# Another order of the same stages on the five engine queues of an attention and expert kernel

### Which function is being tuned?

```python
xn = layernorm(x)                                   # x (64, 256, 256), ctx (64, 120, 256)
K, V = ctx @ Wk.T + bk, ctx @ Wv.T + bv             # 16 heads of 16
Qp = xn @ Wq.T + bq
off = Qp @ Woff.T + boff                            # 5 keys per query and head
loc = mod(arange(-3, 2) + off + arange(256)[:, None], sign_lens)
ix = ((loc / 119 * 2 - 1 + 1) * 120 - 1) / 2
i0 = floor(ix); dx = ix - i0
sk = 0.5 * ((1 - dx) * K[i0] + dx * K[i0 + 1])      # 0 outside of the keys
sv = 0.5 * ((1 - dx) * V[i0] + dx * V[i0 + 1])
x = x + softmax(Qp . sk / 4) @ sv @ Wo.T + bo
m = layernorm(x)                                    # 8 experts, top 2
x = x + sum_e top2(softmax(m @ Wr.T + br))[e] * (m @ We[e].T + be[e])
```

### Which lines change?

The numbers in `PLAN` and in all eight tables of `DIFFER` are others; no other line changes. The diff is cut to some of its lines.

```diff
 PLAN = {
...
-    "fetch": (-0.25, 6.25, 6.25, 7, 7, 7, 8.5, 12.5, 14.5, 16.25, 16.5, 22.75),
-    "times_q": (7.25, 9.75, 13), "load": -40, "store_ix": -1, "positions": 8.25, "head_weights": 47,
-    "load_stream": 54.5, "store": 127.5, "score": (24.5, 24.5, 24.75, 26.25), "soft_top": 27.75, "soft_less": 29.25,
-    "weights": (37.5, 39.25, 40.25, 41.75, 43.5, 45.75, 47, 47.5, 49.5, 50.25),
...
+    "fetch": (0.75, 6.5, 9.5, 10.75, 11.5, 11.75, 13.25, 15.75, 16.5, 17.25, 17.25, 19.75),
+    "times_q": (14, 14.25, 17), "load": -40, "store_ix": -2, "positions": 8.25, "head_weights": 40.5, "load_stream": 50,
+    "store": 141.5, "score": (23.5, 25.25, 25.75, 26.5), "soft_top": 24.5, "soft_less": 30.25, "exponentials": 28,
+    "prob_mid": 30.25, "prob_low": 34.5, "weights": (37.75, 39, 40, 42.5, 43.25, 46.5, 47.5, 48.5, 49, 50.5),
...
 DIFFER = {
     0: {
-        "setup_spread": (-41.75, -33.5, -30.25, -16.75, -11.25, -6.5, 0.5, 3), "load_first": -45.25,
-        "load_router": -57.5, "load_experts": (-55, -33.25, -29, -8.25), "load_tables": -19.25, "setup_parts": -40.5,
-        "setup_keep": -58, "setup_positions": -53.75, "setup_positions_out": -57.5, "setup_queries": -34.5,
-        "setup_queries_hi": -29.25, "setup_differences": -41.75, "setup_biases": -43.75,
-        "setup_experts": (-33.75, -25, -17, 11.75), "setup_experts_hi": (-26, -17.5, -13, 23.75),
-        "setup_experts_lo": (-37, 4.5, 9.75, 12.75), "norm_stats": -58.75, "norm": -54.75, "norm_apply": -56,
...
-        "keys_values": (-51, -11), "differences": -19.25, "queries": (-9.25, -6.5), "queries_out": (-25.75, -21.75),
...
-        "fetch": (-29, -27.5, -23, -21.5, -20.5, -16.5, -15.25, -9.75, -9.5, -9.25, -8.5, 6.25),
...
-        "times_q": (6.25, 9.25, 12.5), "store_ix": -45, "positions": -26.25, "head_weights": 31, "load_stream": 32,
-        "store": 99.25, "score": (21.75, 21.75, 21.75, 23.25), "soft_top": 21.5, "soft_less": 22.75,
...
-        "best": 68, "chosen": 68.75, "others": 69.25, "expert": (68.25, 68.25, 72, 72, 72, 77, 78.75, 80.5),
...
+        "setup_spread": (-11, -7.75, -2.5, -2.5, -2.25, 4.25, 13.25, 14.75), "load_first": -56, "load_router": -59.25,
+        "load_experts": (-42.75, -31.75, -14.5, -8.5), "load_tables": 13.75, "setup_parts": -44, "setup_keep": -46.5,
+        "setup_positions": -42.25, "setup_positions_out": -51.5, "setup_queries": -32.5, "setup_queries_hi": -11.25,
+        "setup_differences": -34.5, "setup_biases": -20, "setup_experts": (-30.75, -23.75, -5.75, -1.25),
+        "setup_experts_hi": (-45.5, -13.75, 0.5, 6.5), "setup_experts_lo": (-39.25, -37.25, -8.5, 11),
...
+        "context": -38.75, "context_out": -48, "keys_values": (-35, -32.75), "differences": -33,
+        "queries": (-21.5, -17.75), "queries_out": (-9.75, -6.5),
...
+        "fetch": (-12.75, -6.25, -6.25, -5.5, -4.5, -4, 0.75, 5, 6, 6, 11, 14),
...
+        "times_q": (3.25, 5.25, 5.75), "store_ix": -42, "positions": -12.25, "head_weights": 32.75,
+        "load_stream": 47.25, "store": 92.75, "score": (20.25, 20.5, 25, 25.25), "soft_top": 21, "soft_less": 22,
...
+        "expert": (69, 69.75, 72.5, 73.25, 73.5, 76.5, 78.75, 80.75),
...
     },
     1: {
...
-        "fetch": (-7, -6, -2.5, -1.25, 1, 2.75, 6.5, 8.75, 9.75, 10.5, 11.75, 16),
-        "load_stream": 31.75, "store": 99.75, "score": (22.5, 25, 25.5, 26), "soft_top": 28.5, "exponentials": 26.25,
+        "fetch": (-4.25, -0.5, 0.25, 1.5, 6.5, 6.75, 7.5, 8.75, 10.5, 12.5, 14.75, 17.75),
+        "store": 107.25, "score": (22.75, 24, 24.75, 27.25), "soft_top": 29.75, "exponentials": 26.5,
...
     6: {
...
-        "fetch": (7, 8.25, 8.5, 11.25, 14.5, 14.5, 14.75, 19.5, 20.75, 22, 22.5, 23.5),
-        "store": 105.75, "score": (23.75, 24, 24.25, 24.25), "soft_less": 27.75, "exponentials": 33.5,
-        "add_values": (39.75, 45.25, 42.25, 48.25, 52, 51, 59.75, 51.75), "fold": 59.75, "project": (55.25, 55.5),
-        "moe_transpose": 64.75, "mx_t_out": 70.25, "mx_split": 63.25, "mx_upper": 71.5, "mx_lower": 72.5,
-        "gate": 75, "expert": (73, 75.25, 79.25, 79.5, 82.5, 85.25, 86.25, 87.75),
+        "fetch": (9.5, 12.25, 13, 25.25, 29, 29.5, 34, 36.5, 37.75, 39.25, 42, 45.75),
+        "load_stream": 84.75, "store": 113.25, "score": (24.75, 24.75, 24.75, 25.5), "soft_top": 28.75,
+        "add_values": (45.5, 44, 45.75, 47.5, 57.25, 51.75, 60.5, 53.25), "fold": 60.5, "project": (56.25, 56.5),
+        "moe_transpose": 65.5, "mx_t_out": 69.25, "mx_split": 64, "mx_upper": 75.25, "mx_lower": 69.75, "router": 68.5,
+        "expert": (82.5, 85, 86.75, 87.5, 90.25, 90.25, 91.25, 92.5),
...
     7: {
...
-        "fetch": (11.25, 12.75, 17.5, 23, 24.25, 25.75, 28.25, 36.5, 36.75, 38.75, 39.5, 46.25),
-        "load_stream": 75.5, "store": 96.25, "score": (25.5, 26.25, 27.75, 28), "soft_top": 26.25, "soft_less": 28,
-        "add_values": (49.75, 45.75, 50.75, 46.75, 52.75, 52.25, 53.25, 54), "fold": 54.25, "project": (60.5, 61.75),
-        "moe_transpose": 68, "mx_t_out": 70.5, "mx_split": 67.75, "mx_upper": 76.75, "mx_lower": 79.5, "router": 72.25,
-        "expert": (73, 76.75, 84.5, 85.25, 86.75, 86.75, 95, 96.5),
+        "fetch": (31.75, 37.25, 42, 42.75, 47.5, 48.25, 49.5, 56.25, 57.25, 59.25, 59.25, 66),
+        "load_stream": 78, "store": 96.25, "score": (25.75, 27, 27.75, 27.75), "soft_top": 25, "soft_less": 26,
+        "add_values": (49.5, 45, 50, 47.25, 52.25, 51.25, 52.75, 54.25), "fold": 57.75, "project": (67.75, 68.5),
+        "moe_apply": 64.5, "moe_transpose": 72.75, "mx_t_out": 71.5, "mx_split": 66.5, "mx_upper": 77.5, "mx_lower": 87,
+        "gate": 90.25, "expert": (81.25, 88.25, 93.25, 93.5, 93.5, 95, 95.75, 99.25),
...
 }
```

More of the change, by code:

```diff
@@ L147 @@
 PLAN = {
[L148 to L152, removed]
@@ L165 @@
[L165 to L169, removed]
@@ new lines @@
+    "context_out": -6.5, "keys_values": (-8, -7.25), "differences": -3.25, "queries": (-1.25, -0.75),
+    "queries_out": (2, 2), "spread": (2, 4.75, 6.5, 8, 11.75, 13.5, 15, 18.75),
+    "bound": (3, 4, 5.5, 9.5, 11.5, 14.5, 17, 18.75),
+    "fetch": (0.75, 6.5, 9.5, 10.75, 11.5, 11.75, 13.25, 15.75, 16.5, 17.25, 17.25, 19.75),
+    "relu": (2.5, 4.25, 5, 5.5, 7.75, 8, 8.75, 8.75, 12.25, 13.75, 15.5, 18.5),
+    "cap": (4, 4.75, 5.25, 6.75, 8, 9.5, 10.25, 11.25, 14.25, 16.5, 18.5, 18.75),
+    "gather": (6, 7.25, 8, 10.5, 13, 16, 16.25, 17.25, 19.5, 19.5), "gather_out": (8.5, 16.25, 20),
@@ new lines @@
+    "add_values": (32.75, 41.75, 46, 46.25, 46.5, 50.5, 52.5, 53), "fold": 56.25, "project": (52.5, 54),
+    "residual": 48.5, "finish": 53.5, "moe_stats": 53.75, "moe_moments": 53.75, "moe_norm": 56.5, "moe_apply": 58.5,
+    "moe_transpose": 62.5, "mx_t_out": 66.5, "mx_split": 62.25, "mx_upper": 67, "mx_lower": 72.75, "router": 63.25,
+    "logits_add": 65.25, "logits_max": 65.25, "logits_less": 66.5, "moe_exponentials": 71.25, "moe_total": 67.25,
+    "moe_inverse": 67.75, "moe_weights": 69.75, "best": 70, "chosen": 67.75, "others": 70.25, "gate": 71.25,
@@ L171 @@
+    "expert": (70, 70.5, 74.25, 75.25, 75.25, 76.75, 79.5, 79.75),
+    "weigh_job": (71.25, 72, 78.25, 80.5, 75.25, 77.5, 78.5, 82), "add_parts": (78.75, 78.75), "add_experts": 89.75,
+    "key_out": (6, 8, 12, 14.5, 17.5, 19.5, 23),
 }
@@ L196 @@
[L196 to L200, removed]
@@ new lines @@
+        "times_q": (3.25, 5.25, 5.75), "store_ix": -42, "positions": -12.25, "head_weights": 32.75,
+        "load_stream": 47.25, "store": 92.75, "score": (20.25, 20.5, 25, 25.25), "soft_top": 21, "soft_less": 22,
+        "exponentials": 27, "soft_total": 22.75, "soft_inverse": 24.5, "soft_weights": 25, "prob_hi": 29,
+        "prob_rest": 30.25, "prob_low": 31, "weights": (34.25, 35.5, 37.5, 38.75, 40.25, 41.5, 43.5, 44.5, 46.25, 47.5),
+        "times_v": (35, 35.75, 39.5, 39.75, 43.5, 44.5, 46, 48, 48.25, 50),
@@ new lines @@
+        "add_values": (19.5, 21.25, 21.75, 24.25, 29, 36.25, 37.75, 37.75), "fold": 39, "project": (49, 49.25),
+        "residual": 37.5, "finish": 54.25, "moe_stats": 54.75, "moe_moments": 56, "moe_apply": 57.5,
+        "moe_transpose": 58.75, "mx_t_out": 59.75, "mx_lower": 59, "router": 60, "logits_add": 59.75,
+        "logits_max": 60.5, "logits_less": 63.75, "moe_exponentials": 64.5, "moe_total": 65, "moe_inverse": 66.25,
+        "moe_weights": 66.75, "best": 67.25, "chosen": 69, "others": 69.5, "gate": 70.75,
@@ new lines @@
+        "expert": (69, 69.75, 72.5, 73.25, 73.5, 76.5, 78.75, 80.75),
+        "weigh_job": (70.75, 71, 69.5, 72.25, 77.5, 78.5, 81.5, 81.75), "add_parts": (64, 65.25), "add_experts": 79.5,
+        "key_out": (5, 5.25, 7.75, 10, 14, 16.5, 17.75),
+    },
+    1: {
+        "norm_stats": -56.25, "norm": -56, "norm_apply": -29.25, "x_transpose": -29.25, "xn_t_out": -23,
+        "xn_split": -21, "xn_upper": -6.75, "xn_lower": -18.5, "position_start": -16, "position_turns": -14.25,
+        "position_modulo": -14.25, "position_below": -12.5, "position_wrap": -12.25, "position": -10.25,
```

(104 more changed lines are left out.)

203 lines of the change are left out of this document (52 added, 151 removed).

### What does the profiler show before the change?

The page is one execution under the profiler, slowest core; times in us unless marked ns, Lnnn a source line. Parts: engine busy times, 40 slices in busy tenths (PEclk is TensorE's granted clock), DMA queues, the critical chain, the costliest instruction groups (busy, mean ns, idle before and its releaser), DMA issues.

```text
span 413.2 us, 10283 instructions; the slowest of 8 cores (407.6 to 413.2 us)
## 1 busy us (share of the span) xinstructions
PE 351.0 (85%) x3054; PEld 223.2 (54%) x3054; DVE 331.1 (80%) x726; ACT 277.3 (67%) x384; POOL 201.2 (49%) x189
## 2 busy tenths in 40 slices
PE   2526867868878999999999999999999998979794
PEld 2314334534445556565666666666765565757563
DVE  2494786787888999999989889899798789997653
ACT  1127998999988989868869769888797831211110
POOL 2015044322853484458464745582639627655413
PEclk9975959999989999999999999999999999998979
DMA  7478788989994995686467726994675411200000
GB/s 171 125 210 224 214 252 183 262 204 260 217 225 137 198 239 169 161 231 188 113 197 190 199 79 178 197 216 157 176 208 168 105 39 32 60 0 26 2 25 26
DMA packets 29549, 64.69 MB, mean 157 GB/s; under 512 B 6965, under 2 KB 15957, under 8 KB 29495
## 3 DMA queue, kind: packets, MB, share of 16 engines
q1 hardware_dynamic: 28684, 64.01, 59.7%
q10 hardware_dynamic: 811, 0.02, 0.1%
HBM read 60.16 MB, written 2.49 MB: 152 GB/s over the span
## 4 chain that ended last, share of the span: by engine, by line
PE 50%; DVE 16%; issue 15%; ACT 10%; DMA 5%; ACTq 1%; DVEq 1%; POOL 1%; POOLq 0%; SPq 0%
PE expert_ps L1727 11%; PE gather_ps L1565 11%; PE spread_ps L1546 4%; PE misc L1606 4%; DMA clip_r<-units_ix 3%; ACT clip_r L905 3%; PE misc L1679 3%; PE misc L1587 3%; PE spread_ps L1727 3%; DVE clip_d L1083 2%; PE misc L1620 2%; ACT clip_r L911 2%; PE expert_ps L1722 2%; DVE prod_v L1233 2%; DMA boff_sb<-in_boff_col 2%
## 5 line engine op out<-in xcount | busy, mean ns | idle before, releaser
L905 ACT ACTIVATE clip_r<-clip_r,cons 128x1024 f32<-128x1024 f32 x96 | 108.5, 1144 | 5.6 <-DMA clip_r<-units_ix 5.6
L911 ACT ACTIVATE clip_r<-clip_r 128x1024 f32<-128x1024 f32 x96 | 99.5, 1054 | 1.7
L831 POOL TENSOR_TENSOR sum_v<-sum_v,prod_v 128x512 f32<-128x512 f32 x56 | 72.7, 1310 | 33.2 <-DVE prod_v L1233 32.8
L1083 DVE TENSOR_SCALAR clip_d<-spread_ps 128x1024 f32<-128x1024 f32 x64 | 77.8, 1216 | 9.2 <-PE spread_ps L1546 9.1
L1565 PE MATMUL gather_ps<-clip_r,dkv 128*32 128x256 f32 x768 | 58.9, 392 | 11.9 <-ACT clip_r L911 7.4
L823 POOL TENSOR_TENSOR gathered<-gathered,q_x 128x512 f32<-128x512 f32 x24 | 30.9, 1292 | 52.8 <-ACT gathered L922 52.8
L1727 PE MATMUL expert_ps<-we_hi,mx_lo 128*128 128x512 f32 x104 | 52.7, 507 | 0.0
L1546 PE MATMUL spread_ps<-pos,spread 128*128 128x256 bf16 x256 | 40.6, 283 | 7.2 <-DVE clip_d L1083 7.2
L1727 PE MATMUL expert_ps<-we_lo,mx_hi 128*128 128x512 f32 x104 | 42.5, 408 | 0.0
L1727 PE MATMUL expert_ps<-we_hi,mx_hi 128*128 128x512 f32 x104 | 42.4, 408 | 0.0
L1352 DVE SCALAR_TENSOR_TENSOR acc<-expert_ps,gate,acc 128x256 f32<-128x256 f32 x68 | 32.5, 481 | 12.0 <-PE expert_ps L1727 7.5
(11 more groups left out here) (148 smaller groups left out, 667.1 us busy)
## 6 DMA issues: line engine op xcount, KB each, us to landing
clip_r<-units_ix SPq DMA_DIRECT2D x96, 512.0 KB, 6.5
x_sb<-in_x SPq DMA_DIRECT2D x8, 256.0 KB, 6.8
gathered<-in_we SPq DMA_DIRECT2D x4, 512.0 KB, 7.0
stream<-in_x SPq DMA_DIRECT2D x8, 256.0 KB, 6.6
out<-stream SPq DMA_DIRECT2D x8, 256.0 KB, 2.3
ctx_sb<-in_ctx SPq DMA_DIRECT2D x8, 120.0 KB, 7.0
pr_part<-pr_parts SPq DMA_DIRECT2D x24, 40.0 KB, 2.8
wkv_sb<-in_wkv SPq DMA_DIRECT2D x1, 512.0 KB, 6.9
```

The lines of the kernel that those rows point to most:

```text
L831: nc.gpsimd.tensor_tensor(s, s, prod_v[:, (m - HP) % VB, :], ALU.add).then_inc(sum_v_done[m % HP], 1)
L905: nc.scalar.activation(clip_of(b, u), clip_of(b, u), ACT.Relu, bias=rowc(R_RAMP), scale=-1.0).then_inc(relu_done, 1)
L911: nc.scalar.activation(clip_of(b, u), clip_of(b, u), ACT.Relu, bias=1.0, scale=-1.0).then_inc(cap_done, 1)
L1083: nc.vector.tensor_scalar(clip_of(b, u), spread_ps[:, :], 0.0, 1.0, ALU.max, ALU.min).then_inc(bound_done, 1)
```

### What were the times without the change?

| | before |
|---|---|
| median of 3 runs | 414.26 us |
| the profiled execution | 414.81 us |
| its span, slowest of 8 cores | 413.2 us (407.6 to 413.2) |
| busy: TensorE | 351.0 us, 85% |
| busy: VectorE | 331.1 us, 80% |
| busy: ScalarE | 277.3 us, 67% |
| busy: GpSimd | 201.2 us, 49% |
| DMA queue of SyncE (q1) | 64.01 MB, 59.7% of 16 engines' span |

### Did it help?

Run time went down by 0.83%.

The new order takes 410.73 us in the median of 8 runs (408.49 to 413.32) against 414.14 us of the kernel before (8 runs, 412.62 to 415.84): 0.9917 of its time, 95% interval 0.9888 to 0.9945, so 3.4 us less. It was timed again later: 0.9905 (0.9867 to 0.9943).

What follows compares the result with a forecast made beforehand. It took TensorE as the limit in the middle, ScalarE from 50 to 150 us and the setup's order from 20 to 50 us. Sum: 414.3 - 2 - 2 + 1 = 411.3 us, 8 times in 10 between 403 and 420.

Steps and rivals of the forecast that it cites:

- The start: From 20 to 50 us no engine is full; moving setup_spread and batch 0's keys, values and queries wins 2 us.
- A third of ScalarE's idle time between 50 and 150 us: ScalarE limits there with 6.6 us idle, the most a new order can give back; a third, 2 us, was counted.
- The fourth load of expert weights: Its 512 KB go ahead of ten fetches of batch 0, 2.4 us, of which 1 us reaches the end as loss.
- The middle and the end left at nothing: From 200 us TensorE is nearly full, hardly 2 us winnable per stretch; middle and last batch's experts were put at no gain.
- SyncE's queue as the way to the other side: Stores ahead of fetches in this in-order queue delay ScalarE, then TensorE: about 421 us; chance of slower 0.31.

### Why was the prediction right, and where its steps were wrong?

The time (411.3 us forecast, 410.73 measured) and the direction were right. The sum that led there, 2 us from the start, 2 us from 50 to 150 us, 1 us given back and nothing from the rest, had the gain in the wrong place. That 3.0 us forecast and 3.4 us measured lie so close is luck.

**Main cause.** The new order keeps TensorE fuller once TensorE sets the pace, from about 200 us on. With the new order from 203 us on alone, the mean of the cores fell by 3.1 us (411.1 to 408.0) and the kernel took 0.9946 of the time; with it up to 200 us alone the kernel took 1.0064. About 1.1 of the 3.1 us come after 340 us, with the last batches' projections and experts, as the new order from 340 us on alone shows. From 200 to 250 us TensorE is busy for 49.18 to 49.24 us of 50 on every core of the new kernel (48.48 to 49.26 when it ran again), where it was for 47.76 to 48.70. In all five traces in which the new order held after 200 us, TensorE's work done grew by 3.6 to 5.2 us against the order of before, and by 0.0 and 0.2 us in the two where the old one did. The whole brings 5.5 to 6.1 us in the mean of the cores; the rest, some 3 us, no part brought by itself. Why isn't settled, and which engine's order carries the gain was not tested. In the traces the new kernel's second execution ends 6.5 us ahead of the kernel before and the two parts together 0.9 us; 3.3 of these 5.6 us are there at 200 us already, where the new kernel and the one that is new until 200 us still share their instructions.

**The start, 2 us forecast, nothing found.** The prediction took two setup_spread operations, 1.27 us, out of the path ahead of batch 0's queries. They went, and what the queries had waited for on every core, GpSimd's part of the normed input, was ready 9 us earlier. But on every core the queries then waited for another operation, ScalarE's conversion of their weights (wq_hi, L1028), which stands in ScalarE's order behind a conversion of expert weights (we_hi, L1032) of 1.04 us; before, it stood ahead of it. Timeline of the new kernel's fastest core, 22 to 37 us:

```profile
26.11 1.04 ACT L1032 CAST we_hi<-prod_v 128x1024 fp32r<-128x1024 f32 x1 [0.20 <-DVE prod_v L1436]
...
27.58 0.61 ACT L1028 CAST wq_hi<-room 128x512 fp32r<-128x512 f32 x1
...
28.34 0.55 PE L1681 MATMUL misc<-xn_hi,wq_lo 128*128 128x256 f32 x1 [2.02 <-ACT wq_hi L1028]
```

Batch 0's queries were ready at 35.4 us in the mean of the cores (34.9 before). On VectorE the biases of the experts, whose moment went from -43.75 to -20, came into the same stretch, ahead of batch 0's first clip. The chain of work of this core, 26 to 31 us, has them, with 2.67 us for one operation:

```profile
26.42 0.42 DVE be_rows L1418
26.93 2.67 DVE gathered L1420
29.70 0.42 DVE be_rows L1424
```

Even so the first gather began at 38.3 us in the mean of the cores (42.6 before). These 4.3 us were lost again: TensorE's work done at 50 us was 0.6 us behind, and batch 0's last ramped clip came at 67.2 us (67.9 before). The prediction looked at what left the path and not at what came onto it.

**A third of ScalarE's idle time between 50 and 150 us, 2 us forecast, not reliable.** TensorE's work done at 150 us was 1.7 us ahead of the kernel before in the mean of the cores, 1.2 when the same kernel ran again, but 2.1 and 2.8 us behind in two kernels with the same instructions up to there. ScalarE was busy for 85.1 to 96.1 us of these 100, by core; before for 91.0 to 95.2. The ceiling was read rightly and the share of it was a guess.

**The fourth load of expert weights, 1 us given back.** Moved ahead of ten fetches of batch 0, it shows no such cost by itself: batch 0's last ramped clip came 0.7 us earlier. No run moved this load alone.

**The middle and the end left at nothing.** This is the step that failed: the prediction put TensorE's full stretches and the end at nothing. The row that it read has 48.01 us of 50, and it said itself that such a stretch can give up to 2 us; from 150 to 340 us there are nearly four of them. TensorE's idle time there fell from 5.8 to 3.7 us in the mean. Its busy time over the whole span shrank as well, by 4.2 us, though the prediction had said that a gain can only come out of idle time: less time at the lower clock (1.8 us) and closer packing of the same products (2.4 us, by modelled ends). With the new order from 203 us on alone the mean of the cores fell by 3.1 us. The end was put at nothing because four expert jobs of batch 6 still separate the last projection from the last transposes; with the new order from 340 us on alone the mean of the cores still fell by about 1.1 us.

**SyncE's queue as the way to the other side.** The prediction feared stores that stand ahead of fetches. It was right that a transfer late in this queue makes the engines wait, wrong in which. The stores did not get in the way: the queue's waits before them fell from 65.1 to 52.9 us. The transfers of positions and the fetches of batches 0 to 2 did. On the slowest core one of 48 KB took 9.49 us behind tables and fetches, and TensorE waited for 3.5 us. Over the 40 cores of five traces with the new start, each us of such waits went with 1.3 us less work by 150 us (correlation -0.79).

How far the new order on SyncE's queue can go wrong is shown by itself: with the compute engines in the old order it took 1.0748 of the time.

**What the prediction did not have: the scatter of the cores.** Slowest and fastest lie 8.8 to 11.3 us apart (before 5.3 to 6.8), and so the slowest core won 2.3 to 3.8 us where the mean won 5.5 to 6.1. The waits for positions and fetches go with it. A second source is TensorE stopping inside a run of products that no semaphore parts, for 1.0 to 4.2 us, each time until 1.3 to 1.7 us after a transfer of 16 KB of instructions had ended. In four traces with the new start (the new kernel's second execution, new until 146 us, new until 200 us, tables loaded earlier) the slowest core is the one that stopped longest.

### What carries over to other kernels?

When only orders change, put a gain where the limiting engine is nearly full for long, not only where it idles visibly: 0.5 to 1 us in each 50 us adds up, and the same products can take less busy time. Read every core, not the slowest alone: a mean that falls by 6 us and a slowest core that falls by 2 to 4 are one gain and one new scatter, with different causes. And be slow to add up tests of parts: here one half lost (1.0064), the other won (0.9946), the whole won most (0.9917 and 0.9905), and of the 5.6 us by which parts and whole differ in the traces 3.3 were there before the instructions differed. The order of one queue alone, made for other engines' orders, cost 7.5%. Where an engine stands with no semaphore to wait for, look at the transfers of its instructions before you blame the order.

### What did the runs show of the hardware?

- The same instructions in the same order took different times to the same point, by core and by execution. Core 0 reached one and the same gather of TensorE at 145.4 us in the new kernel and at 157.8 us in the one that was new until 146 us, and their instructions are the same up to there.
- TensorE's busy time differs with the order of its products: 349.0 us and 344.8 us for the same 3054, of which 1.8 us are the clock. In one case the lower clock came after TensorE had stopped: with a stop of 4.2 us the granted clock of the 10 us around it was 0.86, on a core without the stop 1.00.
- TensorE stopped 32 times in ten traces, for 1.0 to 4.2 us, between products with no semaphore wait between them. Each stop ended 1.3 to 1.7 us after a transfer of 16 KB on the queue that the profile names "instruction".
- A transfer of 48 KB landed after 9.49 us behind four tables (0.8 MB in all) and four fetches of 512 KB each on the same queue, against a median of 3.3 us.
